# The value projection of a graph-attention layer in float32 strips instead of split products, and a new order of the weights

**Trace summary.** One profiled execution on the slowest core, in us unless ns is written; L12 is line 12 of the kernel. 1 busy time (PEld: TensorE's weight loads), 2 busy tenths in 40 slices (PEclk: granted clock), 3 DMA queues, 4 the chain that ended last, 5 costly groups with the idle time before them and its releaser, 6 DMA issues.

```text
span 122.6 us, 4247 instructions
## 1 busy us (share of the span) xinstructions
PE 117.6 (96%) x1898; PEld 100.4 (82%) x1898; DVE 76.5 (62%) x168; ACT 50.2 (41%) x94; POOL 15.7 (13%) x46
## 2 busy tenths in 40 slices
PE   5999998999999999999999999999999999999991
PEld 2489885898699979986998676789998899979690
DVE  5564849964812918461797999604974529599331
ACT  4082074004283500602799929269123224691000
POOL 7302059990000000000000000000000010000000
PEclk9999999999999999999999999999999999999999
DMA  4999999999999999999999999999999300000022
GB/s 119 414 390 420 333 418 419 428 419 417 420 417 407 420 419 422 425 422 414 414 414 422 417 422 323 411 422 419 414 419 403 128 5 5 0 0 0 5 61 68
DMA packets 6621, 39.00 MB, mean 318 GB/s; under 512 B 1254, under 2 KB 1718, under 8 KB 2124
## 3 DMA queue, kind: packets, MB, share of 16 engines
q1 hardware_dynamic: 6348, 38.59, 77.5%
q10 hardware_dynamic: 256, 0.15, 0.6%
HBM read 38.34 MB, written 0.39 MB: 316 GB/s over the span
## 4 chain that ended last, share of the span: by engine, by line
PE 70%; DMA 17%; SPq 5%; DVE 3%; ACT 1%; issue 1%; DVEq 0%
PE acc L851 33%; DMA ring<-weights 17%; PE stat L912 5%; PE stat L914 4%; PE stat L913 4%; PE acc L912 2%; PE aux L912 2%; SPq L353 2%; PE acc L914 2%; PE aux L914 2%; PE aux L913 2%; PE acc L913 2%; PE aux L851 2%; PE aux L979 1%; DVE part L761 1%; PE aux L1021 1%
## 5 line engine op out<-in xcount | busy, mean ns | idle before, releaser
L851 PE MATMUL acc<-k,ring 128*64 128x96 f32 x704 | 31.0, 247 | 0.0
L851 PEld LDWEIGHTS acc<-k,ring 128*64 128x64 f32 x704 | 29.5, 137 | 0.8 <-issue 0.4
L442 ACT CAST w_hi<-ring 128x2048 fp32r<-128x2048 f32 x9 | 16.8, 1899 | 14.1 <-DMA ring<-weights 14.1
L851 PE MATMUL acc<-q,ring 128*64 128x96 f32 x512 | 22.2, 247 | 0.0
L851 PEld LDWEIGHTS acc<-q,ring 128*64 128x64 f32 x512 | 21.3, 137 | 1.0 <-issue 0.8
L663 DVE TENSOR_TENSOR w_lo<-ring,w_hi 128x2048 fp32r<-128x2048 f32 x9 | 20.4, 2283 | 0.1
L417 POOL TENSOR_SCALAR hot<-scratch,ecol_f,code 128x96 bf16<-128x96 f32 x12 | 11.1, 935 | 6.1 <-DVE code L607 6.1
L851 PEld LDWEIGHTS acc<-xc,ring 128*64 128x64 f32 x256 | 10.8, 138 | 1.1 <-DMA ring<-weights 0.8
L851 PE MATMUL acc<-xc,ring 128*64 128x96 f32 x256 | 11.4, 248 | 0.0
L454 ACT CAST w_hi<-ring 128x512 fp32r<-128x512 f32 x12 | 6.5, 616 | 10.7 <-DMA ring<-weights 10.7
L670 DVE TENSOR_TENSOR w_lo<-ring,w_hi 128x512 fp32r<-128x512 f32 x12 | 7.6, 697 | 3.2 <-ACT w_hi L454 3.2
(11 more groups left out here) (190 smaller groups left out, 170.9 us busy)
## 6 DMA issues: line engine op xcount, KB each, us to landing
ring<-weights SPq DMA_DIRECT2D x35, 1024.0 KB, 19.1
ring<-weights SPq DMA_DIRECT2D x2, 512.0 KB, 12.1
x_sb<-xT SPq DMA_DIRECT2D x1, 240.0 KB, 3.0
out<-v2n_all SPq DMA_DIRECT2D x1, 192.0 KB, 2.1
out<-v2n_all SPq DMA_DIRECT2D x2, 96.0 KB, 1.7
x_sb<-xT ACTq DMA_DIRECT2D x1, 144.0 KB, 2.8
b_all<-b SPq DMA_DIRECT2D x6, 16.0 KB
cols_sb<-cols SPq DMA_DIRECT2D x1, 56.0 KB, 6.1
```

The source lines that it names most:

```text
L442: act.copy(w_hi[:, parts_of(c)], ring[:, c % RING]).then_inc(hi_done, 1)
L851: last = nc.tensor.matmul(to[j:j + STRIP, first:first + N], w[:, j:j + STRIP], rhs, start=start, stop=stop)
```

**Timings so far.**

| | before |
|---|---|
| time, median of 3 runs | 124.54 us (124.34 to 124.74) |
| the profiled execution's own time | 124.72 us |
| its span | 122.6 us |
| TensorE (PE) busy | 117.6 us, 96% |
| TensorE weight loads (PEld) | 100.4 us, 82% |
| VectorE (DVE) busy | 76.5 us, 62% |
| ScalarE (ACT) busy | 50.2 us, 41% |
| granted TensorE clock | 1.00 |
| weight stream | 39.0 MB, 410 to 428 GB/s in most slices |

**Task.**

```python
xn = _layernorm(x)
q = xn @ wq.T + bq;   k = xn @ wk.T + bk;   v = xn @ wv.T + bv
q2 = (q @ wiq.T + biq)   # each as 16 heads x 96 x 64
k2 = (k @ wik.T + bik)
v2 = (v @ wiv.T + biv)
scores = einsum('hnd,hmd->hnm', q2, k2) / 8 + mask   # mask: built from src, dst, edge_type
out = einsum('hnm,hmd->hnd', softmax(scores), v2)
x = x + out @ wo.T + bo
# FFN on layernorm(x): router, top 2 of 8, eight experts W1 -> gelu -> W2, weighted sum, added to x
```

**Patch.** Wv is now multiplied in strips of the normalised x, like Wk, and VectorE adds its bias from the accumulator. The cast and subtraction of x, the splits of Wv's four chunks, the scaling of the value rows and the transposes of the values are gone. The order is Q, K, V and then the inner q and k in pairs. Chunk 20, the first of Wiv, is split in four parts; in every split chunk the two products with w_hi now come ahead of the one with w_lo.

```diff
-NATURAL = (WV, WIV, W2)
+NATURAL = (WIV, W2)
-ORDER = [(WQ, 0), (WQ, 1), (WQ, 2), (WQ, 3), (WV, 0), (WK, 0), (WK, 1), (WK, 2), (WV, 1), (WK, 3)]
-ORDER += [(WIQ, 0), (WIQ, 1), (WV, 2), (WIK, 0), (WIK, 1), (WIQ, 2), (WV, 3), (WIQ, 3), (WIK, 2), (WIK, 3)]
+ORDER = [(m, i) for m in (WQ, WK, WV) for i in range(CPM)]
+ORDER += [(m, i) for pair in (0, 2) for m in (WIQ, WIK) for i in (pair, pair + 1)]
-EARLY = (4, 8, 12)
+EARLY = (20,)
...
 # ScalarE
-            act.copy(x_hi[:, :, :], xc[:, :, :]).then_inc(x_hi_done, 1)
...
-            early_split_hi(4)
-            early_split_hi(8)
-            act.wait_ge(rstd_n_ready, 1)
-            value_rows(0)
...
             value_hi(0)
-            early_split_hi(12)
-            split_hi(16)
-            value_rows(1)
-            split_hi(20)
+            value_hi(1)
+            early_split_hi(20)
             softmax_exp(0)
-            value_hi(1)
             softmax_exp(1)
             split_hi(21)
...
 # VectorE
-            early_split_lo(4)
             evacuate(3)
...
-            early_split_lo(8)
...
-            value_tiles(0)
             evacuate(6)
             value_lo(0)
-            early_split_lo(12)
             evacuate(7)
+            value_lo(1)
             build_mask()
-            evacuate(8)
-            evacuate(9)
-            split_lo(16)
-            evacuate(10)
+            for g in range(8, 12):
+                evacuate(g)
+            evacuate(12)
             scores(0)
             scores(1)
-            evacuate(11)
-            value_tiles(1)
-            split_lo(20)
-            value_lo(1)
-            evacuate(12)
+            evacuate(13)
+            early_split_lo(20)
+            evacuate(14)
             normalise(0)
-            evacuate(13)
+            evacuate(15)
             normalise(1)
             split_lo(21)
             split_lo(22)
...
 # TensorE, in split_chunk
+                if c in EARLY:
+                    w_high(0)
+                    for i in range(1, KG):
+                        w_high(i)
+                        w_low(i - 1)
+                else:
+                    pe.wait_ge(hi_done, SPLIT.index(c) + 1)
+                    for i in range(KG):
+                        w_high(i)
+                    pe.wait_ge(lo_done, SPLIT.index(c) + 1)
+                    for i in range(KG - 1):
+                        w_low(i)
+                last = w_low(KG - 1)
...
 # TensorE, order of the work
-            split_chunk(4, x_hi, x_lo, stat)
+            group_chunk(4, xn, ready_normed)
             group_chunk(5, xn, ready_normed)
-            group_chunk(6, xn, ready_normed)
-            group_chunk(7, xn)
+            for c in range(6, 10):
+                group_chunk(c, xn)
...
-            split_chunk(8, x_hi, x_lo, stat)
-            group_chunk(9, xn)
+            group_chunk(10, xn)
+            group_chunk(11, xn)
+            pair_chunk(12, q)
...
-            values_transposed(0)
-            pair_chunk(10, q)
-            pair_chunk(11, q)
...
-            split_chunk(12, x_hi, x_lo, stat)
...
-            pair_chunk(13, k)
+            pair_chunk(13, q)
             pair_chunk(14, k)
-            pair_chunk(15, q)
-            split_chunk(16, x_hi, x_lo, stat)
+            pair_chunk(15, k)
...
+            pair_chunk(16, q)
             pe.wait_ge(keys_out, 3)
             pe.wait_ge(evac, GROUPS.index((WIK, 1)) + 1)
             all_scores(0)
-            pe.wait_ge(cells_out, 1)
-            values_transposed(1)
             pair_chunk(17, q)
```

More of the change, by code:

```diff
@@ L49 @@
 SPLIT = [c for c in range(CHUNKS) if ORDER[c][0] in NATURAL]
-GROUPS = [(WQ, i) for i in range(CPM)] + [(WK, 0), (WK, 1)]
+GROUPS = [(WQ, i) for i in range(CPM)] + [(WK, 0), (WK, 1), (WV, 0), (WV, 1)]
 GROUPS += [(m, i) for pair in (0, 2) for m in (WIQ, WIK) for i in (pair, pair + 1)]
-EARLY = (4, 8, 12)
-HALVES = 4
+EARLY = (20,)
 STACK = 3 * EXPERTS
@@ L104, in gnn_ffn_kernel @@
         x1_sq = k2
-        x_hi, x_lo = h_hi, h_lo
         hid = q
@@ L186, in gnn_ffn_kernel @@
         w_landed = [sem(f"w_landed{i}") for i in range(RING)]
-        half_landed = sem("half_landed")
         row_i_ready = sem("row_i_ready")
@@ L212, in gnn_ffn_kernel @@
         early_lo = sem("early_lo")
[L213 to L217, removed]
         cells_out = sem("cells_out")
@@ L347, in _ @@
                         sp.wait_ge(chunk_done, old + 1)
[L348 to L353, removed]
+                sp.dma_start(ring[:, c % RING], weights[c]).then_inc(w_landed[c % RING], 16)
                 if c == 0:
@@ L446, in early_split_hi @@
                     act.wait_ge(chunk_done, SPLIT[SPLIT.index(c) - PARTS] + 1)
[L447 to L450, removed]
+                landed(act, c)
                 for i in range(KG):
-                    if c == HALVES and i == KG // 2:
-                        landed(act, c)
                     act.copy(w_hi[:, parts_of(c), i], ring[:, c % RING, i])\
                         .then_inc(hi_done if i == KG - 1 else early_hi, 1)
-            def value_rows(h):
-                act.wait_ge(chunk_done, done_count(WV, h))
-                act.activation(cut(nat, h), stat[0:N, :], ACT.Copy, scale=rstd_n[:, 0:1]).then_inc(v_nat, 1)
             def value_hi(i):
-                act.wait_ge(v_ready, i + 1)
+                act.wait_ge(evac, GROUPS.index((WV, i)) + 1)
                 act.copy(quad(v_hi, i), quad(v, i)).then_inc(v_hi_done, 1)
@@ L590, in evacuate @@
                     dve.wait_ge(chunk_done, done_count(m, i))
-                    to, count = quad(k, i), KG
-                row = {WQ: 0, WK: 1, WIQ: 2, WIK: 3}[m]
+                    to, count = quad({WK: k, WV: v}[m], i), KG
+                row = {WQ: 0, WK: 1, WIQ: 2, WIK: 3, WV: 4}[m]
                 from_ = tiles(group_bank[m, i], count)
@@ L672, in early_split_lo @@
                         .then_inc(lo_done if last else early_lo, 1)
[L674 to L677, removed]
             def value_lo(i):
@@ L687, in attention_sum @@
                     .then_inc(ao_ready, 1)
-            dve.wait_ge(x_hi_done, 1)
-            dve.tensor_tensor(x_lo[:, :, :], xc[:, :, :], x_hi[:, :, :].bitcast(F32), ALU.subtract).then_inc(x_lo_done, 1)
             dve.wait_ge(rstd_done, 1)
@@ L903, in split_chunk, with w_high, w_low @@
                 m, kg, h = chunk_of(c)
-                if c not in EARLY:
-                    pe.wait_ge(lo_done, SPLIT.index(c) + 1)
                 out_ = to[0:N, first:end]
-                for i in range(KG):
-                    kt = KG * kg + i
+                def w_high(i):
+                    if c in EARLY:
+                        pe.wait_ge(*((hi_done, SPLIT.index(c) + 1) if i == KG - 1 else (early_hi, early_count(c, i))))
+                    kt, w = KG * kg + i, w_hi[:, parts_of(c), i, first:end]
+                    nc.tensor.matmul(out_, hi[:, kt], w, start=(m != W2 and kt == 0), stop=False)
+                    nc.tensor.matmul(out_, lo[:, kt], w, start=False, stop=False)
+                def w_low(i):
                     if c in EARLY:
                         pe.wait_ge(*((lo_done, SPLIT.index(c) + 1) if i == KG - 1 else (early_lo, early_count(c, i))))
[L911 to L914, removed]
+                    kt = KG * kg + i
+                    return nc.tensor.matmul(out_, hi[:, kt], w_lo[:, parts_of(c), i, first:end], start=False,
+                                            stop=(kt == KT - 1))
+                if c in EARLY:
+                    w_high(0)
[10 more added lines that the diff above has]
+                last = w_low(KG - 1)
                 last.then_inc(chunk_done, 1)
@@ L940, in _ @@
             strips(stat, 256, ones, rdiag[:, 0], True, True).then_inc(rstd_done, 1)
-            pair_chunk(2, xc)
             pe.wait_ge(key_w_ready, 1)
@@ L946, in _ @@
                                  start=True, stop=True).then_inc(keys_done, 1)
+            pair_chunk(2, xc)
             pair_chunk(3, xc)
-            pe.wait_ge(x_lo_done, 1)
-            pe.wait_ge(evac, 1)
-            split_chunk(4, x_hi, x_lo, stat)
             def ready_normed(kt):
@@ L954, in ready_normed @@
                     pe.wait_ge(xn_ready, kt // KG + 1)
+            group_chunk(4, xn, ready_normed)
             group_chunk(5, xn, ready_normed)
-            group_chunk(6, xn, ready_normed)
-            group_chunk(7, xn)
+            for c in range(6, 10):
+                group_chunk(c, xn)
             pe.wait_ge(late_landed, 32)
             nc.tensor.transpose(aux[3][:, 0:2 * KT], late_rows[:, :], ident[0:2 * KT, 0:2 * KT]).then_inc(late_done, 1)
-            split_chunk(8, x_hi, x_lo, stat)
-            group_chunk(9, xn)
[L964 to L969, removed]
-            pe.wait_ge(late_out, 1)
-            values_transposed(0)
-            pair_chunk(10, q)
-            pair_chunk(11, q)
+            group_chunk(10, xn)
+            group_chunk(11, xn)
+            pair_chunk(12, q)
+            pe.wait_ge(late_out, 1)
```

(15 more changed lines are left out.)

**After the run.** Run time went up by 2.6%.

| | before | after |
|---|---|---|
| time, median of 4 runs each | 124.64 us (124.34 to 125.06) | 127.65 us (127.49 to 128.72) |
| ratio after to before | | 1.0258, 95% interval 1.0226 to 1.0291 |
| the profiled execution's own time, its span | 124.72, 122.6 us | 127.49, 125.8 us |
| TensorE matmuls and weight loads | 1,898 each | 2,098 each |
| granted TensorE clock | 1.00 | 1.00 |

A ratio leaves out runs more than 1.5% above the fastest of their kernel.

A forecast was written before the change was run, and what follows sets the result against it. ScalarE's gapless run from the landing of chunk 20 was taken to bound the first attention products, so of TensorE's 2.4 us only 0.5 passes: 124.54 - 0.5 = 124.0 us, between 123.4 and 124.6.

The forecast's parts named there:

- Strips take 2.69 us for a chunk, split chunks 3.03, the transposes go, so TensorE reaches chunk 20 at 64.0 us: TensorE up to chunk 20: 0.3 us less for each of four chunks, two transposes of about 0.5 us gone; 64.0, not 66.4.
- Weight stream and landing of chunk 20 stay: Weight loads: the stream at its full rate has no reason to bring chunk 20 sooner than 59.13 us.
- ScalarE cannot follow, so of the gain only 0.5 us passes, and the first attention products start 16.9 us behind the landing of chunk 20: ScalarE's run from chunk 20's landing: values' copy ends at 76.0 instead of 76.11; TensorE, ready near 74.1, idles 1.9 us.
- Behind that nothing changes: From the first attention products to the end: only the order of equal matmuls changes, so the 0.5 us gain stands.
- The way to be slower is a late chunk 20, 125.0 us: Wv's ring slots come free only after TensorE multiplies them; chunk 20 landing 1 us late gives 125.0; slower had chance 0.12.

**Why the prediction was wrong.**

The main cause: with Wv in strips (64 weight columns stationary, the 96 nodes moving), TensorE executes twenty chunks of strips in a row and uses up 256 instructions in 5.4 us (128 matmuls of 42 ns, each with its weight load), while under the full weight stream the next 16 KB of its instructions came only every 6.0 to 6.6 us, 6.2 on average. It pauses eight times between 21 and 65 us, 4.7 us in all, and each stretch behind a pause takes 0.1 to 0.2 us longer than undisturbed (5.50 us for 127 matmuls, where 42 ns each make 5.34). These some 5.9 us swallow the 2.7 us or so that the strips do save, and 3.2 more: TensorE reaches chunk 20, the first of Wiv, at 69.58 instead of 66.39 us, and the kernel became 3.0 us slower (127.65 against 124.64 us).

Shown by runs: with Wv's strips alone put into the old kernel, in its old order, there are seven pauses and 127.75 us. With the loads of ten chunks left out of the changed kernel, so that the weight stream falls silent under the same matmuls, the pauses stop (198 and 192 matmuls without a break). With a shorter silence that leaves two pauses, the kernel took 124.38 us, the time of before. In that run chunk 20 landed 0.4 us later than in the changed kernel (59.58 against 59.16); taken off 124.38, this gives an estimate of 124.0 us for the change without most of its pauses, which is the time that was forecast (the ten runs lay between 123.72 and 125.76 us).

The delay lies ahead of the packet that brings the instructions: under the stream it came 3.4 to 4.2 us after TensorE had gone on, and 1.0 to 1.4 us after it where the stream had just run out. Whether the packet is held up in the DMA engines, in the memory or elsewhere isn't shown. A shorter backlog was no cure: with at most three transfers of 1 MB outstanding, 3.4 us of pauses remained.

The old kernel was safe without a sign of it in the profile. From 20 to 70 us it executed 879 matmuls and 877 weight loads, 256 instructions in 7.3 us, which is slower than the 6.2 us at which blocks came to the changed kernel. A split chunk there took 3.0 us for 24 instructions; that it lets the supply get ahead of the strips is read from these rates and was not tested by itself.

The Trainium skill, page "Runtime: NRT & Kernel Launch", section "Instruction fetch mechanics", says that an engine's instruction memory is refilled in blocks of 16 KiB, 256 instructions, by a DMA queue of the sequencer's own. The trace agrees: 16 packets of 16 KB for 4,196 TensorE instructions, and between 21 and 65 us a pause after about every 256. The Trainium skill, in the same section, calls the cost of crossing a block mostly hidden; here the measurement differs, with up to 1.1 us for one block.

Point by point:

- *Strips take 2.69 us for a chunk, split chunks 3.03, the transposes go, so TensorE reaches chunk 20 at 64.0 us.* This step failed. The 2.69 us came from three chunks of strips between two split ones, and it was carried to twenty in a row; there the mean from the start of the fifth chunk to that of chunk 20 (18.30 to 69.58 us, less about 1.7 us for other matmuls) is 3.1 us. The prediction put the supply of instructions at nothing; it cost some 5.9 us. Taken off 69.58, that gives 63.7, near the 64.0, so the saving in work was about right (its 2.4 us are those of the chunks and transposes; the waits for the splits of Wv's first two chunks, 0.45 and 0.20 us before, have no price in it).
- *Weight stream and landing of chunk 20 stay.* Right: ScalarE began to cast it at 59.16 against 59.13 us.
- *ScalarE cannot follow, so of the gain only 0.5 us passes, and the first attention products start 16.9 us behind the landing of chunk 20.* Not reached in the changed kernel, where TensorE came later than ScalarE. With weights left out, the way from landing to products took 16.9 us in two runs, and in the one where chunk 20 landed near its old time TensorE waited 1.4 us for it (1.9 forecast). The mechanism was right, but in the changed kernel another one ended last.
- *Behind that nothing changes.* Right: from the first attention products to the last copy 43.5 us (79.75 to 123.26), before 43.6 (76.58 to 120.14).
- *The way to be slower is a late chunk 20, 125.0 us.* Not what happened; the loss came from the supply of instructions, which the prediction did not consider.

**What to carry to other kernels.**

Count instructions, not only busy time: replacing a few long matmuls (24 instructions in 3.0 us) by many short ones (128 in 2.7 us) can cost more than it saves when the instructions are fetched by DMA beside a full weight stream. In this trace such pauses stand as "issue" on an engine that waits for nothing, at equal numbers of instructions and in the middle of a loop. The kernel with long matmuls spread between its runs of short ones had no such pauses; a unit cost read between two such breaks does not hold for a longer run.

**What the runs showed of the hardware.**

- While weights moved at about 411 GB/s, blocks of 256 TensorE instructions came 6.0 to 6.6 us apart, and an engine that used one in 5.4 us paused up to 1.1 us at each; with the stream silent there was no pause at 5.4 us a block.
- A packet of instructions came 3.4 to 4.2 us after TensorE's restart under the full stream, and 1.0 to 1.4 us after it where the stream had just run out; TensorE went on 2.3 to 2.7 us behind the packet under the stream.
- A float32 matmul with 128 stationary columns and 96 moving ones took 112 ns; two with 64 columns each took 84 ns.
